# Softmax reciprocals narrowed on VectorE and widened on GpSimd, with the attention steps of K, V and the products with V moved

**Trace summary.** One profiled execution on the slowest core, in us unless ns is written; L12 is line 12 of the kernel. 1 busy time (PEld: TensorE's weight loads), 2 busy tenths in 40 slices (PEclk: granted clock), 3 DMA queues, 4 the chain that ended last, 5 costly groups with the idle time before them and its releaser, 6 DMA issues.

```text
span 980.6 us, 16866 instructions
## 1 busy us (share of the span) xinstructions
PE 848.0 (86%) x4880; PEld 647.0 (66%) x4880; DVE 723.4 (74%) x1711; ACT 641.8 (65%) x1454; POOL 61.1 (6%) x98
## 2 busy tenths in 40 slices
PE   6999798887999999999967677878888869898996
PEld 4663338886787899977722355555555544798896
DVE  5347786775989788775689489988988886555674
ACT  2547594555988768765646477777877768543476
POOL 1000001100002010000010000000000000112011
PEclk9998999999999999999979799999998999998798
DMA  3260001000000000000000565565756520000022
GB/s 97 75 235 6 0 0 44 0 0 23 1 0 22 1 1 1 0 2 0 1 0 0 116 143 130 129 148 112 163 112 151 112 60 1 1 0 1 12 76 86
DMA packets 42912, 50.58 MB, mean 52 GB/s; under 512 B 6384, under 2 KB 24944, under 8 KB 42352
## 3 DMA queue, kind: packets, MB, share of 16 engines
q1 hardware_dynamic: 41440, 49.57, 20.7%
q10 hardware_dynamic: 1296, 0.42, 0.2%
q0 software_dynamic: 128, 0.00, 0.0%
HBM read 12.21 MB, written 4.19 MB: 17 GB/s over the span
## 4 chain that ended last, share of the span: by engine, by line
PE 57%; DVE 19%; issue 9%; ACT 8%; SPq 4%; DMA 1%; DVEq 1%; ACTq 0%
PE bank L1063 54%; SPq L381 4%; PE bank L1276 3%; DVE ring L621 2%; DVE ring L709 2%; DVE ring L696 2%; DVE pts L718 2%; ACT hl_hi L911 2%; ACT ring L974 1%; DVE ring L680 1%; ACT y_hi L931 1%; DVE hl_lo L666 1%; DMA stk<-spl 1%; DVE ring L656 1%; DVE X L583 1%
## 5 line engine op out<-in xcount | busy, mean ns | idle before, releaser
L954 ACT ACTIVATE ring<-bank,bl 128x512 f32<-128x512 f32 (+1 forms) x252 | 154.6, 651 | 58.3 <-PE bank L1063 56.8
L974 ACT ACTIVATE ring<-ring,den 128x256 f32<-128x256 f32 x256 | 127.6, 502 | 53.0 <-DVE den L696 51.7
L696 DVE CUSTOM_DVE_ANT_0 ring<-bank,mbias 128x256 f32<-128x256 f32 x256 | 96.8, 418 | 35.9 <-PE bank L1063 35.6
L1276 PE MATMUL bank<-ident,ring 128*128 128x128 f32 x512 | 82.0, 285 | 30.3 <-DVE pts L718 29.0
L1063 PE MATMUL bank<-stk 128*128 128x256 f32 x256 | 77.5, 386 | 25.1 <-DVE den L696 14.2
L1063 PE MATMUL bank<-hl_hi,w_hi 128*128 128x512 f32 (+1 forms) x252 | 93.5, 371 | 5.2 <-DVE hl_lo L666 2.9
L1063 PE MATMUL bank<-hl_hi,w_lo 128*128 128x512 f32 (+1 forms) x252 | 93.4, 371 | 0.0
L1063 PE MATMUL bank<-hl_lo,w_hi 128*128 128x512 f32 (+1 forms) x252 | 93.4, 371 | 0.0
L431 POOL COPY ring<-X 128x512 f32 (+1 forms) x64 | 43.2, 675 | 768.2 <-PE bank L1063 426.8
L1276 PEld LDWEIGHTS bank<-ident,ring 128*128 128x128 f32 x512 | 60.3, 145 | 37.4 <-DVE pts L718 26.8
L1063 PEld LDWEIGHTS bank<-stk 128*128 128x128 f32 x256 | 43.5, 201 | 58.9 <-DVE den L696 25.1
(11 more groups left out here) (210 smaller groups left out, 2087.1 us busy)
## 6 DMA issues: line engine op xcount, KB each, us to landing
stk<-spl SPq DMA_DIRECT2D x256, 128.0 KB, 2.4
ring<-in_x_tok SPq DMA_DIRECT2D x32, 128.0 KB, 2.2
X<-in_x_feat SPq DMA_DIRECT2D x4, 1024.0 KB, 8.9
out_x<-ring SPq DMA_DIRECT2D x32, 128.0 KB, 1.8
ring<-in_wih_t SPq DMA_DIRECT2D x4, 256.0 KB, 2.6
ring<-in_whh_t SPq DMA_DIRECT2D x4, 256.0 KB, 3.0
adjs<-in_adj SPq DMA_DIRECT2D x1, 256.0 KB, 3.1
adjt<-in_adj_t SPq DMA_DIRECT2D x1, 256.0 KB, 3.4
```

The source lines that it names most:

```text
L696: ins = dve.tensor_tensor_reduce(pr(j0)[:, h * N:(h + 1) * N], bank[3 + j0 % 2][:, h * N:(h + 1) * N], mbias[:, r, h, :], -1.0, -NEG, ALU. ...
L954: act.activation(ring[:, 2 * gate + u, 0:width], bank[2 * gate + u][:, 0:width], ACT.Tanh if gate == 2 else ACT.Sigmoid, bias=bl[:, p - 1, ...
L974: ins = act.activation(pr(j0)[:, h * N:(h + 1) * N], pr(j0)[:, h * N:(h + 1) * N], ACT.Exp, scale=-1.0, bias=den[:, j0, h:h + 1], accum_ou ...
L1276: ins = pe.transpose(bank[5 + j2 % 2][:, q * P:(q + 1) * P], pr(j2)[:, q * P:(q + 1) * P], ident[:, :])
```

**Timings so far.**

| what | value |
|---|---|
| time, median of 3 runs | 987.62 us (987.56 to 990.82) |
| the profiled execution | 982.39 us, span 980.6 us |
| PE, DVE, ACT, POOL busy over the span | 86%, 74%, 65%, 6% |
| the same in 680 to 720 us, within the attention stage | 33.0, 36.5, 31.5 and 1.8 us of 40 |
| reciprocals on DVE, 128x128, x64 | 56.3 us, 921 ns each |
| transposes of the exponentials on PE, x512 | 82.0 us, 285 ns each |
| `stk<-spl` transfers, x256, 128 KB each | 2.4 us from issue to landing |

**Computes.**

```python
x = _layernorm(x + _L0_gnn_ref(x, adj, ...))   # graph convolution, two batch norms
x = _layernorm(x + _L1_gnn_ref(x, adj, ...))   # two graph convolutions, four LSTMs
x = _layernorm(x + _L2_gnn_ref(x, L2_gnn_W, adj))   # the stage of the change
x = _layernorm(x + _L3_gnn_ref(x, ..., adj, src, dst))   # edge attention

def _L2_gnn_ref(h, W, adj):
    qkv = h @ W
    ...
    mask = jnp.where(adj == 0, -jnp.inf, 0.0)
    scores = jnp.einsum('bhid,bhjd->bhij', q, k) / np.sqrt(HEAD_DIM) + mask
    attn = jax.nn.softmax(scores, axis=-1)
    out = jnp.einsum('bhij,bhjd->bhid', attn, v)
    return out.transpose(0, 2, 1, 3).reshape(Bn, Nn, OUT_DIM)
```

**Change tried.** VectorE takes the reciprocals of the eight sums of a batch alone (eight columns), into two more columns of `den`; GpSimd multiplies them into blocks of ones, 32 side by side, between its copies of X. K's projection goes from step 1 to step 4, V's from step 3 to step 5. The products with V come 7 steps after the scores (5 before), the copy of the transposed reciprocals 7 (6), the output 8 (7).

```diff
--- before.py
+++ after.py
@@ -189,7 +189,7 @@
                   "z1_copied", "z1_low", "gates_ready", "gates_read", "prod", "c_done", "tc_ready", "h_new",
                   "h_high", "h_done"]
         names += ["xs_a", "q_pe", "k_pe", "v_pe", "q_hi", "k_hi", "q_lo", "k_lo", "v_c", "stk00", "stk01", "stk10", "stk11", "s_done",
-                  "max_on", "mx", "ex", "tp", "tp_a", "tp_d", "av", "rc", "rc_t", "rc_c", "av_c"]
+                  "max_on", "mx", "ex", "tp", "tp_a", "tp_d", "av", "rc", "rc_b", "rc_t", "rc_c", "av_c"]
         names += ["xs_e", "xqv", "xq_c", "xv_c", "xq_l", "xv_l", "z_done", "z_c", "lr", "e_done", "e_c",
                   "tr_e", "sm_e", "exd", "att", "tr_a", "at_c",
                   "xs_o", "vt", "vt_c", "vt_h", "vt_l", "yt", "yt_c", "o_pe", "bs", "nm", "aggr_on", "st3", "lgo", "rso", "o_fin", "out0", "out1"]
@@ -222,9 +222,9 @@
 
             return j // 2 % 2, j // 4, j % 2
 
-        Q_AT, K_AT, V_AT, V_COPY_AT = 0, 1, 3, 6
-
-        EXP_LAG, TURN_LAG, RC_LAG, AV_LAG, RC_COPY_LAG, OUT_LAG = 1, 3, 2, 5, 6, 7
+        Q_AT, K_AT, V_AT, V_COPY_AT = 0, 4, 5, 6
+
+        EXP_LAG, TURN_LAG, RC_LAG, AV_LAG, RC_COPY_LAG, OUT_LAG = 1, 3, 2, 7, 7, 8
         ACT_TURNS = (1, 4, 6)
 
         def turned(j, by_act):
@@ -442,7 +442,27 @@
                     pool.wait_ge(s["w_h"], T + m)
                     pool.tensor_tensor(w_lo[:, q % 2, j], w_stage(q)[:, j], w_hi[:, q % 2, j].bitcast(F32),
                                        ALU.subtract).then_inc(s["w_l"], 1)
-            copies("ln2", "v_pe", "xs_a")
+
+            def attend(t, u, k):
+                if inside(t, T):
+                    pool.wait_ge(s["ln2"], t + 1)
+                    if past(t, 2):
+                        pool.wait_ge(s["v_pe"], t - 1)
+                    pool.tensor_copy(xs_r(u), X[:, cols(t, W)]).then_inc(s["xs_a"], 1)
+                for lag, b in ((2, 1), (1, 0)):
+                    old = older(t, u, k, lag, T)
+                    if old:
+                        t1, _, _ = old
+                        pool.wait_ge(s["rc"], 2 * t1 + (b + 1))
+                        if past(t1, 1):
+                            pool.wait_ge(s["rc_t"], 2 * t1 + (b - 1))
+                        for r in range(2):
+                            one = den[:, 4 * b + r:4 * b + r + 3:2, 4:6].rearrange("p x (h o) -> p x h o", o=1)
+                            heads = lambda v: v.rearrange("p (x h c) -> p x h c", x=2, h=2)
+                            ins = pool.tensor_tensor(heads(rc_r(b, r)), one.to_broadcast([P, 2, 2, DH]),
+                                                     heads(ones[:, :]), ALU.mult)
+                        ins.then_inc(s["rc_b"], 1)
+            over(pool, T, 2, attend, 4)
             copies("ln3", "xqv", "xs_e")
             pool.wait_ge(s["xqv"], T)
 
@@ -703,12 +723,8 @@
                         b = j1 // 4
                         dve.wait_ge(s["ex"], 8 * t1 + (j1 + 1))
                         if past(t1, 1):
-                            dve.wait_ge(s["rc_t"], 2 * t1 + (b - 1))
-                        for r in range(2):
-                            one = den[:, 4 * b + r:4 * b + r + 3:2, 2:4].rearrange("p x (h o) -> p x h o", o=1)
-                            ins = dve.reciprocal(rc_r(b, r).rearrange("p (x h c) -> p x h c", x=2, h=2),
-                                                 one.to_broadcast([P, 2, 2, DH]))
-                        ins.then_inc(s["rc"], 1)
+                            dve.wait_ge(s["rc_b"], 2 * t1 + (b - 1))
+                        dve.reciprocal(den[:, 4 * b:4 * b + 4, 4:6], den[:, 4 * b:4 * b + 4, 2:4]).then_inc(s["rc"], 1)
                     w = unit(t, u, j, TURN_LAG, T)
                     if w and w[2] not in ACT_TURNS:
                         t2, _, j2 = w
@@ -1280,7 +1296,7 @@
                     if w and w[2] % 4 == 3:
                         t3, u3, j3 = w
                         b = j3 // 4
-                        pe.wait_ge(s["rc"], 2 * t3 + (b + 1))
+                        pe.wait_ge(s["rc_b"], 2 * t3 + (b + 1))
                         if b or past(t3, 1):
                             pe.wait_ge(s["rc_c"], 2 * t3 + b)
                         for r in range(2):
```

**Predicted.** The prediction took a closed loop through transfers, TensorE and K to bound each pair: 12.4 + 2.9 + 4.1 = 19.4 us against 15.1, +4.3 fifteen times (+65), about 3 back in the tail, giving 1050 us, range 1025 to 1082.

**Outcome.**

| | before | after |
|---|---|---|
| median of the runs made together | 987.71 us (987.56 to 990.82) | 1055.05 us (1054.21 to 1058.65) |
| span of the profiled execution | 980.6 us | 1053.0 us |

The account below looks back on a forecast made before the run.

Parts of the forecast that it names:

- a loop of 19.4 us: Attention stage: closed path per batch pair of transfers 12.4, TensorE 2.9 and K to its low half 4.1 us.
- Transfers, 12.4 us: Stacking transfers of a pair: from the end of K's low half to the landing of the stack's second half, 12.4 us.
- TensorE from those scores to K, 2.9 us: TensorE, step-2 scores to K: two score products of 0.50, eight transposes and products with V of 1.07, about 2.9 us.
- K's product to its low half, 4.1 us: K's product, 1.12 us, and some 3 more until its low half is written; 4.65 before, 4.1 taken without the reciprocal.
- The pair before, 15.1 us: Old kernel's attention stage: one batch pair takes 15.1 us, from one low half of K to the next.
- The tail, 3 us back: Tail of the kernel: about 3 us regained against the +65 us of the fifteen loops.
- SyncE's waits before, 4.8 us at the longest: SyncE in the old kernel: waits up to 4.8 us per pair, always for the low half of K.
- The gain that was not seen: VectorE: reciprocals taken off it, about 3.5 us per pair, gain up to 3 us per pair if VectorE set the period.
- The other outcome that the prediction allowed for: Attention stage: loop falls below VectorE's old period, gain some 2 us per pair, 955 us; chance of faster 0.06.

**Why the prediction was right.**

**The main cause.** K's projection at step 4 stands, in TensorE's program order, behind the step-2 scores of the pair before. Those wait for that pair's whole stack (the high and low halves of its Q and K, laid over 128 rows by sixteen transfers), and the transfers start only when that pair's K is written in both halves. This closes a loop that every pair must run through end to end, 20.56 us on average against 15.79 per pair before. With K alone put back to step 1 and all else changed, the kernel took 948.85 us in place of 1055.05; with only K and V moved in the old kernel it took 1037.86 in place of 985.33.

**The forecast** was 1050 us, from a loop of 19.4 us against 15.1 per pair, fifteen times. Measured: 1055.05 us, 20.47 us in the pair read closely. By terms:

- *Transfers, 12.4 us:* measured 12.34 from the end of K's low half to the last landing, in both traces nearly the same. With twelve transfers in place of sixteen (the product of the two low halves left out) they took 9.78 us, and the kernel 1023.93: they stand in the loop, though TensorE took back 0.7 of the 2.6 us (the mean pair went from 20.56 to 18.71). SyncE starts them 0.64 us apart, and the last lands 2.47 us after its start.
- *TensorE from those scores to K, 2.9 us:* mis-sized; it took 4.35. The granted clock was 0.54 of full speed in 702.9 to 706.4 us, so mostly the lower of the two levels, 1.2 GHz, after a stall. The same sequence (scores, transposes, products with V, next scores) took 3.57 us there and 2.07 four steps later, at a clock of 1.00: 1.5 us per pair. The windows of the kernel after show it (stretch, length, busy time of PE, PEld, DVE, ACT and POOL, granted clock, share and GB/s of the DMA):

```profile
702.90:706.40 3.50, 3.48 (x24) 2.27 (x24) 1.38 (x5) 1.28 (x5) 0.00 (x0) 0.54 0.00 0
710.30:712.30 2.00, 2.00 (x27) 1.32 (x25) 2.00 (x8) 1.49 (x7) 0.41 (x2) 1.00 0.00 0
```

- *K's product to its low half, 4.1 us:* 3.66 (707.27 to 710.93).
- *The pair before, 15.1 us:* that was one pair; the mean over the stage is 15.79, so the loss is 4.77 us per pair and not 4.3.
- *The tail, 3 us back:* about 2.0. From the first pair's low half of K to the sixteenth's the kernel after took 73.4 us more (307.85 against 234.44), its first low half came 1.0 us later, and from the sixteenth to the end it took 199.4 us against 201.4 (0.7 of the 2.0 within the stage). The spans thus differ by 72.4 us. The medians differ by 67.3, since the profiled execution of the old kernel, 982.39 us, lay 5.3 below its median.

The mechanism was right, but that the total came within 5 us is in part luck. The loop was put 1.1 us too short (19.4 against 20.47) and the pair before 0.7 too short, and in the difference the two mostly cancel: against the mean pair of 15.79, the same loop would have given 3.6 us per pair and some 1039 us. The prediction also read SyncE's waits before, 4.8 us at the longest, as always for the low half of K. The line that the row names writes Q's low half as well, and 22 waits in 200 us are more than one per pair; the sum does not use this reading.

**The gain that was not seen.** Taking the wide reciprocals off VectorE was said to be worth up to 3 us per pair if VectorE set it. Alone it is worth 1.87 (15.79 to 13.92 us) of the 3.1 that VectorE was spared, and the kernel took 953.87 us. In 580 to 740 us, which lie in the stage in all these kernels, ScalarE was then busy 133.5 us of 160 and VectorE 124.8, where VectorE had 141.7 and ScalarE 120.8 before. The other outcome that the prediction allowed for, a gain to 955 us, is thus close to the time of the change without K's move (948.85 us with K alone put back). With K's move, VectorE was busy 84.0 us of the 160, and the freed time became waiting.

**The order of the engines.** The loop rests on TensorE taking K's product only after the scores: K's input had been copied at 692.73, and its product started at 707.27, 14.5 us later. The Trainium skill, "PSUM — Partial Sum Buffer", section "Engine vs sequencer instructions", says that matmuls start and complete in program order and that the queues of ScalarE, VectorE and GpSimd are strictly first in, first out; this trace agrees.

ScalarE's order closes the loop as well. In the kernel after, K's product ended at 708.29 us, but ScalarE copied it only at 709.57, behind the exponentials of the step-3 scores (from 708.09) and a copy of transposes (709.09). The chain that ended last goes through those exponentials and not through K's product, which had 1.28 us to spare; the prediction had this wait in its 4.1 us. An earlier product alone does not open the loop, as the kernel with K at step 2 shows: K's product started at 684.43 us, and ScalarE copied it at 690.41, behind a copy that waited 2.58 us; that kernel took 982.69 us, no better than the old one.

The Trainium skill, "Perfetto Trace Analysis", section "Identifying the Most-Contended Engine", advises to optimize the engine with the highest occupancy first. VectorE, busy for 141.7 of the 160 us before (TensorE's matmuls 128.1, ScalarE 120.8), was that by busy time, and unloading it alone did help; the measured 1055.05 us show that a loop over several engines can outweigh it.

**What to carry to other kernels.**

Before moving work in a pipeline of in-order engines, list for the moved instruction what stands ahead of it on its engine, and follow each of those waits back: if one leads to the product of the same instruction one pass earlier, the whole path becomes the floor of a pass, however idle the engines are. Follow it on every engine that handles the result, since a copy queued behind the wrong wait closes the loop as well. A change made of several parts deserves a run of each: here one part was worth 3.3% and another cost 5.1%.

**What was not expected of the hardware.**

- VectorE's reciprocal took 0.92 us for 128x128 and 0.20 us for 128x8: about 6.0 ns per further column (0.72 us over 120 columns), while its plain copy of 128x512 took 0.68 us in all. GpSimd's multiplication of 128x128 took 0.40 us, so writing the reciprocals side by side by multiplication is cheap even there.
- Somewhat shorter waits did not raise TensorE's clock. With twelve transfers the stalls ahead of TensorE's step-2 scores were 0.97 and 1.94 us, against 2.28 with sixteen, yet the granted clock of the stretch behind them was 0.50 and 0.52, against 0.54. With the products with V back at their old lag the stall was 0.54 us in the pair shown, and the granted clock of the 1.6 us behind it was 1.00. Why was not tried further.
